# FC1 scales read from DRAM already spread over 128 partitions, instead of spread by a TensorE matmul

### Which function is being tuned?

```python
xn = _layernorm(x)                                  # x: (8, 2048, 1024) float32
x = x + attn(xn) + ffn(xn)                          # causal attention, softmax over the whole (t, s) plane

def _dequant(q, scales, g):                         # g = 128
    K, N = q.shape
    w = (q.astype(float32) - 128.0).reshape(K // g, g, N) * scales[:, None, :]
    return w.reshape(K, N)

def ffn(x):
    h = (x - mu) * rsqrt(var + EPS) * ln_gamma + ln_beta
    w1 = _dequant(fc1_q, fc1_scales, 128)           # (1024, 4096)
    y = silu(h @ w1 + fc1_bias)
    w2 = _dequant(fc2_q, fc2_scales, 128)           # (4096, 1024)
    return x + 0.5 * (y @ w2 + fc2_bias)
```

### What was edited?

The scales of FC1 are passed to the kernel as an array [8, 128, 4096], each row repeated 128 times. A unit's load of scales reads a tile of 128 x 512 (256 KB) instead of a row of 512 (2 KB). The broadcast matmul is gone, and VectorE reads the scales from SBUF in place of PSUM.

```diff
-    s1_h = nc.dram_tensor("s1", [ND, FF], F32, kind="ExternalInput").ap()
+    s1_h = nc.dram_tensor("s1", [ND, 128, FF], F32, kind="ExternalInput").ap()
@@
                 rd(sync, ldq[k % 2], B_dqq[k % 2][:],
                    q1_h[g * 128:(g + 1) * 128, fb * 512:(fb + 1) * 512])
-                dq_ld[k] = rd(sync, ldq[k % 2], B_dqs[k % 2][0:1, 0:512],
-                              s1_h[g:g + 1, fb * 512:(fb + 1) * 512])
-
-            @block.tensor
-            def _(tensor, g=g, fb=fb, k=k):
-                tensor.wait_ge(ldq[k % 2].h, dq_ld[k])
-                if k >= 2:
-                    tensor.wait_ge(ve.h, ve_stt1[k - 2])
-                i = tensor.matmul(P[4 + k % 2][:, 0:512], M_pones[:1, :],
-                                  B_dqs[k % 2][0:1, 0:512], start=True, stop=True)
-                mm.inc(i)
-
-            mm_bc = mm.n
-
-            @block.vector
-            def _(vector, g=g, fb=fb, k=k, mm_bc=mm_bc):
+                dq_ld[k] = rd(sync, ldq[k % 2], B_dqs[k % 2][:],
+                              s1_h[g, :, fb * 512:(fb + 1) * 512])
+
+            @block.vector
+            def _(vector, g=g, fb=fb, k=k):
...
-                vector.wait_ge(mm.h, mm_bc)
+                vector.wait_ge(ldq[k % 2].h, dq_ld[k])
...
                 i = vector.scalar_tensor_tensor(B_dqf[k % 2][:], B_dqq[k % 2][:], -128.0,
-                                                P[4 + k % 2][:, 0:512], ALU.add, ALU.mult)
+                                                B_dqs[k % 2][:], ALU.add, ALU.mult)
@@
-    s1b = np.ascontiguousarray(s1)
+    s1b = np.ascontiguousarray(np.broadcast_to(s1[:, None, :], (ND, 128, FF)))
```

### What did one profiled run look like?

How to read it: one execution, slowest core, us unless ns; L and a number is a source line. 1 busy time by engine, 2 the same in 40 slices (tenths; PEclk the granted TensorE clock), 3 DMA queues, 4 the chain that set the end, 5 groups by cost and what they waited for, 6 DMA issues and landing times.

```text
span 3009.6 us, 27371 instructions; the slowest of 8 cores (2973.4 to 3009.6 us)
## 1 busy us (share of the span) xinstructions
PE 2449.6 (81%) x10628; PEld 1073.5 (36%) x10628; DVE 683.8 (23%) x910; ACT 755.9 (25%) x882; POOL 275.0 (9%) x547
## 2 busy tenths in 40 slices
PE   0259999997878977477677999999934799999998
PEld 0124444443333433122222444444401244444443
DVE  3423311113443333222212000000034322211222
ACT  3211321112333323144444333333334200000000
POOL 1000000000000000011121334333400000000000
PEclk9879988998888988677677999999956799999999
DMA  7535622312221110222221413232165432233330
GB/s 232 146 78 82 148 43 42 56 29 84 98 70 56 43 49 29 67 74 70 70 64 42 84 44 70 56 84 50 35 218 204 153 96 86 84 98 98 98 98 14
DMA packets 355471, 251.62 MB, mean 84 GB/s; under 512 B 180256, under 2 KB 311344, under 8 KB 354960
## 3 DMA queue, kind: packets, MB, share of 16 engines
q1 hardware_dynamic: 238496, 152.23, 18.8%
q10 hardware_dynamic: 113664, 75.51, 9.3%
q0 software_dynamic: 3184, 22.14, 2.3%
HBM read 140.76 MB, written 75.50 MB: 72 GB/s over the span
## 4 chain that ended last, share of the span: by engine, by line
PE 70%; ACT 9%; DVE 7%; DMA 5%; issue 4%; ACTq 3%; POOL 1%; SPq 1%; DVEq 0%; POOLq 0%
PE P L350 40%; PE P L1367 21%; PE P L861 7%; ACTq L205 3%; PE P L1097 2%; DMA hxn<-B_sl 2%; DMA B_dq2s<-s 1%; ACT L1122 1%; ACT L1162 1%; ACT L1315 1%; DVE B_dq2f L1306 1%; ACT A_w2h L1315 1%; DVE C_w2l L1323 1%; SPq L200 1%; ACT L804 1%
## 5 line engine op out<-in xcount | busy, mean ns | idle before, releaser
L1367 PE MATMUL P<-A_w2h,B_ygh 128*128 128x512 bf16 x1024 | 400.6, 391 | 112.5 <-DVE C_w2l L1323 112.5
L350 PE MATMUL P<-B_hth,A_w1h 128*128 128x512 bf16 x1024 | 395.3, 386 | 47.5 <-DVE C_w1l L1133 33.0
L1367 PE MATMUL P<-A_w2h,B_ygl 128*128 128x512 bf16 x1024 | 402.3, 393 | 0.0
L1367 PE MATMUL P<-C_w2l,B_ygh 128*128 128x512 bf16 x1024 | 402.0, 393 | 0.0
L350 PE MATMUL P<-B_htl,A_w1h 128*128 128x512 bf16 x1024 | 394.9, 386 | 0.0
L350 PE MATMUL P<-B_hth,C_w1l 128*128 128x512 bf16 x1024 | 394.4, 385 | 0.0
L350 PE MATMUL P<-B_xth,C_wh 128*128 128x512 bf16 x512 | 208.3, 407 | 167.6 <-DMA B_xtl<-hxn 98.8
L1162 ACT ACT_TABLE_LOAD x128 | 164.2, 1283 | 469.4 <-PE P L350 354.1
L350 PE MATMUL P<-B_xtl,C_wh 128*128 128x512 bf16 x512 | 208.0, 406 | 0.0
L350 PE MATMUL P<-B_xth,C_wl 128*128 128x512 bf16 x512 | 207.8, 406 | 0.0
L1367 PEld LDWEIGHTS P<-A_w2h,B_ygh 128*128 128x128 bf16 x1024 | 101.8, 99 | 260.1 <-issue 146.5
(11 more groups left out here) (146 smaller groups left out, 2666.9 us busy)
## 6 DMA issues: line engine op xcount, KB each, us to landing
hy<-B_yst ACTq DMA_DIRECT2D x64, 512.0 KB, 6.8
B_dqq<-q SPq DMA_DIRECT2D x64, 256.0 KB
B_ygh<-hy SPq DMA_DIRECT2D x32, 512.0 KB, 4.1
B_ygl<-hy SPq DMA_DIRECT2D x32, 512.0 KB, 5.4
B_dq2q<-q SPq DMA_DIRECT2D x32, 512.0 KB
B_dq2s<-s SPq DMA_DIRECT2D x32, 512.0 KB
A_x<-x POOLq DMA_DIRECT2D x16, 512.0 KB, 28.2
hattn<-B_ast ACTq DMA_DIRECT2D x16, 512.0 KB, 2.6
```

The lines of the kernel that those rows point to most:

```text
L350: i = tensor.matmul(psum_ap, lhsT[a][lslc(g)], rhsT[b][rslc(g)], start=(n == 0), stop=(n == 23))
L1367: i = tensor.matmul(P[pb + h2][:, 0:512], (B_ygh, B_ygl)[a][:, fc * 256 + jj * 128:fc * 256 + (jj + 1) * 128], (A_w2h, C_w2l)[c][:, fc * D ...
```

### How fast was the old version?

| | us |
|---|---|
| time, median of 2 runs (lowest, highest) | 3024.97 (3018.56, 3031.37) |
| the profiled execution's own time | 3011.2 |
| span of its slowest core, which the profile shows | 3009.6 |
| busy in it: TensorE, ScalarE, VectorE, GpSimd | 2449.6, 755.9, 683.8, 275.0 |
| first and last broadcast matmul of the FC1 scales start at | 1267.3, 1638.7 |
| broadcast matmuls of the FC1 scales, 128 instructions | 108.5 |

### What happened to the run time?

New time over old: 0.9925, so faster.

The kernel after takes 3000.64 us (median of 43 runs) beside 3024.91 us before (median of 42). The ratio is 0.9925, 95% interval 0.9899 to 0.9951: about 23 us less, inside the stated range of 2970 to 3014 us. The interval leaves out executions in which the cores of one die ran at a lower clock than those of the other, which happens with either kernel.

What follows compares the result with a forecast made beforehand. The prediction took FC1's eight preparation gaps, paced by ScalarE waiting through VectorE for the broadcast, as the limit. 6 us less a block, about 2 us taken back by larger loads: 8 x 4 = 32 us, giving 2993 us, range 2970 to 3014.

Steps and rivals of the forecast that it cites:

- Where the time is set: FC1, tokens 0 to 511: TensorE waits for all eight units of a block, so time is eight gaps plus the matmuls.
- ScalarE's pace as the floor: In FC1's gaps without the broadcast: 1.94 us a unit, 15.5 instead of about 22 us, 6 us less a block.
- What the loads take back: In FC1's gaps: 512 KB a unit land in about 2.6 us, four units not loaded ahead lose about 2 us a block.
- Blocks with a store: FC1's eight blocks were all counted alike, at 4 us gained each: 8 x 4 = 32 us.
- The other side: FC1's gaps: 256 KB scale loads expose their landing on each pair, 3.5 us a unit instead of 2.9; 38 us more, 3063 us.
- The clock: FC1's gap and just after: already at 1.2 GHz, so an idle TensorE starts the matmuls no colder; no change.

### Why was the prediction right, and which term was too small?

**The main cause.** FC1's weights are prepared in gaps of TensorE, eight of them, and within a gap the pace was set by a chain: a load buffer is freed by VectorE's operation, the next load is issued, lands, its scales are broadcast by TensorE, and VectorE's operation two units later can start. A pair of units took 5.88 us: 2.8 us of landing, 2.3 us of broadcast, 0.7 us of VectorE. The change takes the broadcast out of this chain and makes the landing longer, 4.8 us in one block. Take as the stretch the time from the first to the last VectorE subtraction of FC1's dequantization, mean of the eight cores. With the broadcast removed and the loads left small (nearly all units then use wrong scales), it falls from 373.4 to 324.9 us (48.5 us less). With the large loads added and the broadcast kept, it rises to 402.5 us (29.1 us more). With both, as in the change, it is 351.2 us: 48.5 us gained by the one, 26.3 us of them taken back by the other, 22.2 us left, which is 0.73% of the kernel's time beside the measured 0.75%. The chain itself is shown by the loads: with four load buffers in place of two, and the broadcast kept, the stretch takes 324.9 us.

**Where the time is set.** The prediction said that TensorE waits for all eight units of a block while ScalarE's copies stand behind the last Silu, so that the gap is paid in full. That was right: from the end of the stretch to the end of the kernel it takes 1361.4 us before and 1363.8 us after, and TensorE's gap in one block went from 24.8 to 21.4 us. What the prediction did not see is that the broadcast itself waits for a load that is issued late. It named VectorE's wait for the broadcast as the limit; the landing ahead of it, 2.8 us, is longer than the broadcast's 2.3 us.

**ScalarE's pace as the floor.** The prediction took 1.94 us a unit, and 6 us a block for a chain without broadcast. In the kernel after, the first four units of a block follow each other at 1305.01, 1306.95, 1308.90 and 1310.84 us; without large loads all eight do, and the gain was 48.5 / 8 = 6.1 us a block. Right.

**What the loads take back.** This step was too small, and its price was read from rows that don't show it. The prediction said about 2 us a block, from the pace of FC2's dequantization taken as the rate of its bytes: 5.16 us for 1 MB, so 2.6 us for 512 KB. It measured 26.3 / 8 = 3.3 us. FC2's pace is that of its engines: VectorE's operation (1.22 us), ScalarE's table load and copy (1.28 + 1.06 us) and VectorE's subtraction (1.22 us) follow one another, 4.89 us a unit, and in 160 us VectorE waited only about 5.5 us for loads. So 5.16 us is no more than an upper bound for what 1 MB needs, and that 2 us came as near to 3.3 us as it did is partly luck. A rate would also be the wrong measure for a transfer that is asked for only after the buffer is free: what counts is the time from issue to landing. In the kernel after a scale tile lands 4.1 us (median) after its issue, VectorE's operation takes 0.69 us, and a pair of units takes 5.0 to 5.6 us where ScalarE would take 3.9. Two such pairs a block take back 3.3 of the 6.1 us, so a block gains 2.8 us instead of 4; eight blocks gain 22 us instead of 32. Four load buffers with the same bytes bring the stretch to 323.7 us although a tile then lands after 5.1 us (median): it is the late request that costs, not the bytes.

**Blocks with a store.** The prediction took all blocks alike. Where ScalarE first issues the stores of y, before its first copy, loads and broadcasts of the next units ran under these issues already: before the change, in one such block, two pairs wait (2.74 and 2.00 us of ScalarE's time), in one block without a store three (1.95, 2.02 and 1.94 us). Taking the broadcast away with the loads left small is worth 53.7 - 48.7 = 5.0 us there and 48.1 - 41.2 = 6.9 us elsewhere; the change brought 2.0 and 3.7 us.

**The other side.** The prediction's way to a slower kernel was a landing exposed on every pair, with 3.5 us a unit and 38 us more in all. In the kernel after the landing is exposed, but on two of four pairs, and a unit of such a pair takes 2.5 to 2.8 us: with the broadcast gone the pair (5.0 to 5.6 us) is shorter than before (5.88 us), so the change could not lose by this. A unit takes 3.5 us (6.93 us a pair) where the large loads and the broadcast are both in the chain, and that costs 29.1 us in the stretch; the agreement with the prediction's 3.5 us is luck, since it was meant for a kernel without the broadcast.

**The clock.** The prediction said that an idle TensorE would start the matmuls no colder than one with broadcasts. In both kernels the first 2.5 us after the gap are at 0.50 of full clock, that is 1.2 GHz, and a block's 96 matmuls take 22.4 to 23.8 us before and 22.3 to 23.5 us after, on the core that each profile shows. Right. (In the gap itself the clock is not at that level from the start: after the change it is 1.00 up to 1307.00 us, 4 us into an idle gap, and 0.50 from 1308.70 us; before, it is 1.00 up to 1419.00 us, 2 us into the gap, and 0.50 from 1421.00 us, with the broadcasts running.) The broadcasts bought no clock.

### What carries over to other kernels?

In a double-buffered preparation, write down the loop from "buffer freed" over issue, landing and each engine to "buffer freed" again, and compare it with the pace of the busiest engine; an operation costs its time only if it stands in that loop, and a larger transfer costs its longer landing there even where the DMA engines have time to spare (they were busy for a share of 0.57 in the gap). Before an operation is traded for bytes, see whether earlier loads would hide it: here two more buffers gained 48.5 us in the stretch with the broadcast left in, more than twice the 22.2 us of the trade. Before a pace is taken for a rate of transfers, look whether anything waits for them. And where the slowest core's time scatters by more than the effect, measure the touched stretch on all cores of one execution.

### What was not expected of the hardware?

The landing of a tile grew with what was in flight. A scale tile of 256 KB, issued 0.4 us behind a q tile of 256 KB, landed after 4.1 us (median; q 3.1 us) with two buffers and after 5.1 us (2.9 to 8.4) with four. The Trainium skill, "DMA: Bandwidth & Descriptors", in the section "Anatomy of one DMA", gives a fixed cost of about 2.0 us and bytes over 436 GB/s on top, for transfers that GpSimd issues; here SyncE issues them. By that a lone tile would be an estimated 2.6 us and both together 3.2 us from the first issue. The measured 3.1 us, and 4.1 + 0.4 = 4.5 us for both, with eight cores running, lie above it.

In FC1's preparation ScalarE pays a table load of 1.28 us before every copy, also where the instruction before it was the same copy, and of its floor of 1.94 us a unit this is two thirds. In the kernel after the table loads of one block's first four copies start at 1305.01, 1306.95, 1308.90 and 1310.84 us, each with a copy of 0.63 us behind it and nothing else between. The Trainium skill, "ScalarE activation tables: per-element evaluation and per-set limits", section on table sets in the compiler and the runtime, says that the compiler's back end places table loads per block; in this kernel each copy stands in a `@block.scalar` function of its own, which agrees with the trace. The same trace shows the other case: the copies of the attention's V out of PSUM stand eight to such a function, each with a wait of its own, and 32 of them have 4 table loads.

```profile
L1111 ACT ACT_TABLE_LOAD x64 | 82.1, 1283 | 71.0 <-DVE B_dqf L1102 49.1 <-issue 21.3
L673 ACT ACTIVATE C_vh<-P 128x512 bf16<-128x512 f32 x32 | 19.1, 598 | 123.2 <-PE P L350 123.1
L673 ACT ACT_TABLE_LOAD x4 | 5.1, 1283 | 20.3 <-PE P L350 20.3
```

So copies gathered in one function shared a load. Whether it can be done for FC1's copies, and would lower the 1.94 us a unit, was not tried.
